# Expert biases gathered by GpSimd into six-place rings, row statistics mostly on VectorE, expert weights loaded into the first stage's buffers, constants shared between the stages

## The edit

- First stage: DVE now computes variance + 1e-5, the negated mean, the reciprocal and the mean square of the normalised row (six small operations a group); GpSimd keeps one power over a tile of eight values (both scales) and one product. bn_stats and bn_aggr move within DVE's order. ScalarE's normalisation of tile i+4 moves behind the copy of U of tile i.
- The expert weights W become a tensor shared by the first two stages. The first stage's X, WIN, acc, WSraw and step_c are views of it, and ScalarE's queue loads each half of W at the end of the first stage, when its last reader or store is done.
- A second small product gives each tile's expert on all partitions (EB), and in the second stage GpSimd gathers the biases by it, four tiles ahead, into YE with six places, in an unrolled program. ScalarE issues no bias loads any more.
- ident, own and iota are loaded once and shared; some semaphores are merged.

```diff
@@ -77,37 +77,31 @@
         RX, RN, RA = 3, 4, 2
         SW = NE + 8
         WS = sb("WS", [P, KD, D + NE])
-        WSraw = sb("WSraw", [P, KD, NSH, D])
-        WIN = sb("WIN", [P, KD, DIN])
+        X = W[:, 0, 0:RX * R * D].rearrange("p (b r d) -> p b r d", r=R, d=D)
+        WIN = W[:, 0, RX * R * D:].rearrange("p (k d) -> p k d", d=DIN)
+        acc = W[:, 1, 0:RA * R * D].rearrange("p (b r d) -> p b r d", r=R, d=D)
+        WSraw = W[:, 1, RA * R * D:RA * R * D + KD * NSH * D].rearrange("p (k n d) -> p k n d", n=NSH, d=D)
         normw = sb("normw", [P, KD])
         ebias = sb("ebias", [P, NE])
-        shift_c = sb("shift_c", [P, NSH + 1, D])
         const = sb("const", [P, D])
-        ident = sb("ident", [P, P])
         before = sb("before", [P, P])
         before16 = sb("before16", [P, P], BF16)
         ones = sb("ones", [P, P], BF16)
-        iota = sb("iota", [P, NE])
         down = sb("down", [P, 1])
         tileno = sb("tileno", [NE, NX])
-        mhalf = sb("mhalf", [P, R])
-        epsln = sb("epsln", [P, R])
-        epsrms = sb("epsrms", [P, R])
         zero = sb("zero1", [P, D])
-        X = sb("X", [P, RX, R, D])
-        bn = sb("bn", [P, R, 6])
+        bn = sb("bn", [P, 2, R, 6])
         mv = sb("mv", [P, 2, R, 2])
-        veps = sb("veps", [P, R])
-        msq = sb("msq", [P, R])
-        msqe = sb("msqe", [P, R])
-        vrms = sb("vrms", [P, R])
-        rstd = sb("rstd", [P, 2, R])
-        neg = sb("neg", [P, R])
+        both = sb("both", [P, 2, 2, R])
+        inverse = sb("inverse", [P, R])
+        scaled = sb("scaled", [P, R])
+        mhalf = sb("mhalf", [P, 2, R])
+        scale = sb("scale", [P, 3, 2, R])
+        neg = sb("neg", [P, 2, R])
         nmean = sb("nmean", [P, 2, R])
-        rrms = sb("rrms", [P, 3, R])
         XN = sb("XN", [P, RN, R, D])
+        shift_c = XN[:, RN - 1, 0:NSH + 1, :]
         XT = sb("XT", [P, 2, KD, P])
-        acc = sb("acc", [P, RA, R, D])
         sc = sb("sc", [P, 2, R, SW])
         scm = sb("scm", [P, R, NE + TOPK])
         ex = sb("ex", [P, R, NE + TOPK])
...
@@ -256,46 +250,33 @@
         @block.gpsimd
         def _(pool):
             nc.gpsimd.memset(zero[:], 0.0).then_inc(s_z, 1)
-            nc.gpsimd.memset(epsln[:], 1e-5)
-            nc.gpsimd.memset(epsrms[:], 1e-6)
             nc.gpsimd.memset(mhalf[:], -0.5).then_inc(s_pool, 1)
             pool.wait_ge(s_pool, 1)
 
-            def stats(g):
-                b = 1 + 6 * g
-                tt = nc.gpsimd.tensor_tensor
-                pool.wait_ge(s_mv, R * (g + 1))
+            def scales(g):
+
+                pool.wait_ge(s_var, 4 * (g + 1))
+                if g >= 3:
+                    pool.wait_ge(s_U, R * (g - 2))
+                nc.gpsimd.tensor_tensor(scale[:, g % 3, :, :], both[:, g % 2, :, :], mhalf[:], ALU.pow).then_inc(s_rrms, 1)
+                pool.wait_ge(s_rrms, g + 1)
                 if g >= 2:
                     pool.wait_ge(s_xn, R * (g - 1))
-                tt(veps[:], mv[:, g % 2, :, 1], epsln[:], ALU.add).then_inc(s_pool, 1)
-                tt(neg[:], zero[:, 0:R], mv[:, g % 2, :, 0], ALU.subtract).then_inc(s_pool, 1)
-                pool.wait_ge(s_pool, b + 1)
-                tt(rstd[:, g % 2, :], veps[:], mhalf[:], ALU.pow).then_inc(s_pool, 1)
-                pool.wait_ge(s_pool, b + 3)
-                tt(nmean[:, g % 2, :], neg[:], rstd[:, g % 2, :], ALU.mult).then_inc(s_rstd, 1)
-                tt(msq[:], rstd[:, g % 2, :], rstd[:, g % 2, :], ALU.mult).then_inc(s_pool, 1)
-                pool.wait_ge(s_pool, b + 4)
-                tt(msqe[:], msq[:], mv[:, g % 2, :, 1], ALU.mult).then_inc(s_pool, 1)
-                pool.wait_ge(s_pool, b + 5)
-                tt(vrms[:], msqe[:], epsrms[:], ALU.add).then_inc(s_pool, 1)
-                pool.wait_ge(s_pool, b + 6)
-                if g >= 3:
-                    pool.wait_ge(s_U, R * (g - 2))
-                tt(rrms[:, g % 3, :], vrms[:], mhalf[:], ALU.pow).then_inc(s_rrms, 1)
+                nc.gpsimd.tensor_tensor(nmean[:, g % 2, :], neg[:, g % 2, :], scale[:, g % 3, 0, :], ALU.mult).then_inc(s_rstd, 1)
 
             def scatter(g):
-                wait_apart(pool, s_pos, g + 1, s_passed)
+                wait_apart(pool, s_place, 5 * (g + 1), s_passed)
                 for r in range(R):
                     for k in range(TOPK):
                         nc.gpsimd.indirect_dma_start(
                             out=rows[:, :], out_offset=bass.IndirectOffsetOnAxis(ap=posu[:, g % RN, r, k:k + 1], axis=0),
                             in_=XN[:, g % RN, r, :], in_offset=None).then_inc(s_scat[g % RN], 16)
 
-            stats(0)
-            stats(1)
+            scales(0)
+            scales(1)
...
@@ -304,7 +285,7 @@
 
         @block.scalar
         def _(act):
-            for dst, src in ((WIN[:], t["win"]), (WSraw[:], t["ws"])):
+            for dst, src in ((WIN, t["win"]), (WSraw, t["ws"])):
                 act.dma_start(dst, src).then_inc(s_w, 16)
 
...
@@ -312,7 +293,7 @@
                 act.wait_ge(s_rstd, g + 1)
                 if r == 0 and g >= RN:
                     act.wait_ge(s_scat[g % RN], 16 * TOPK * R * (g // RN))
-                nc.scalar.activation(XN[:, g % RN, r, :], X[:, g % RX, r, :], ACT.Identity, scale=rstd[:, g % 2, r:r + 1],
+                nc.scalar.activation(XN[:, g % RN, r, :], X[:, g % RX, r, :], ACT.Identity, scale=scale[:, g % 3, 0, r:r + 1],
                                      bias=nmean[:, g % 2, r:r + 1]).then_inc(s_xn, 1)
 
             def turned(i):
...
@@ -348,14 +329,19 @@
             for i in range(NT):
                 if i + 1 < NT:
                     turned(i + 1)
-                if i + R < NT:
-                    normal(i + R)
                 if i % R == 1 and i > R:
                     exponents(i // R - 1)
                 projected(i)
+                if i + R < NT:
+                    normal(i + R)
                 if i == R * TURN + 3:
                     start_vectors()
             exponents(NGR - 1)
+            act.wait_ge(s_acc, NT)
+            act.dma_start(W[:, 0, :], t["wr"][:, 0, :]).then_inc(s_wr, 16)
+            for b in range(RA):
+                act.wait_ge(s_st[b], 16 * (NGR // RA))
+            act.dma_start(W[:, 1, :], t["wr"][:, 1, :]).then_inc(s_wr, 16)
             act.wait_ge(s_z, 1)
             zero_tails(act, 1)
             act.wait_ge(s_tst, 16 * NE)
...
@@ -423,13 +410,31 @@
             def moments(g, r):
                 if r == 0:
                     dve.wait_ge(s_x[g % RX], 16 * (g // RX + 1))
-                nc.vector.bn_stats(bn[:, r, :], X[:, g % RX, r, :]).then_inc(s_bn, 1)
+                nc.vector.bn_stats(bn[:, g % 2, r, :], X[:, g % RX, r, :]).then_inc(s_bn, 1)
 
             def mean_var(g, r):
                 if r == 0 and g >= 2:
                     dve.wait_ge(s_rrms, g - 1)
                 dve.wait_ge(s_bn, R * g + r + 1)
-                nc.vector.bn_aggr(mv[:, g % 2, r, :], bn[:, r, :]).then_inc(s_mv, 1)
+                nc.vector.bn_aggr(mv[:, g % 2, r, :], bn[:, g % 2, r, :]).then_inc(s_mv, 1)
+
+            def variances(g):
+
+                dve.wait_ge(s_mv, R * (g + 1))
+                if g >= 2:
+                    dve.wait_ge(s_rrms, g - 1)
+                var = mv[:, g % 2, :, 1]
+                nc.vector.tensor_scalar(both[:, g % 2, 0, :], var, 1e-5, None, ALU.add).then_inc(s_var, 1)
+                nc.vector.tensor_scalar(neg[:, g % 2, :], mv[:, g % 2, :, 0], -1.0, None, ALU.mult)
+                dve.wait_ge(s_var, 4 * g + 1)
+                nc.vector.reciprocal(inverse[:], both[:, g % 2, 0, :]).then_inc(s_var, 1)
+
+            def mean_squares(g):
+
+                dve.wait_ge(s_var, 4 * g + 2)
+                tt(scaled[:], mv[:, g % 2, :, 1], inverse[:], ALU.mult).then_inc(s_var, 1)
+                dve.wait_ge(s_var, 4 * g + 3)
+                nc.vector.tensor_scalar(both[:, g % 2, 1, :], scaled[:], 1e-6, None, ALU.add).then_inc(s_var, 1)
 
             def with_constant(g):
                 dve.wait_ge(s_xn, R * (g + 1))
...
@@ -559,21 +564,23 @@
                 moments(0, r)
             for r in range(R):
                 mean_var(0, r)
+            variances(0)
+            mean_squares(0)
             nc.vector.memset(mask[:, 0:2, :], 0.0)
             nc.vector.memset(pairs[:, 0:2, :], 0.0)
             nc.vector.memset(counts[:, 0, :], 0.0)
             nc.vector.memset(ones[:], 1.0)
             dve.wait_ge(s_w, 32)
...
+                if ahead and r in (1, 2):
+                    moments(g + 2, 2 * r - 2)
+                    moments(g + 2, 2 * r - 1)
                 top(g, r)
-                if g + 2 < NGR:
-                    mean_var(g + 2, r)
+                if ahead and r == 2:
+                    for c in range(R):
+                        mean_var(g + 2, c)
                 experts(g, r)
+                if ahead and r == 2:
+                    variances(g + 2)
```

(156 more changed lines are left out.)

32 lines of the change are left out of this document (11 added, 21 removed).

## What the kernel has to compute

```python
x = L0_attn_x                      # (8, 1024, 256), float32
xn = _layernorm(x)
x = x + _L0_attn_ref(xn, ...) + _L0_ffn_ref(xn, ...)

# attention part: a linear recurrence per channel (512 channels, 16 states)
h = _rmsnorm(x, norm_w)
u = h @ Win + b_in
u = conv_general_dilated(u, conv_w, causal, 4 taps, per channel) + conv_b
def step(hc, u_t):
    hc = einsum('bdr,drs->bds', hc, A) + u_t[:, :, None] * Bv[None]
    y = einsum('bds,ds->bd', hc, Cv)
    return (hc, y)
return y @ Wout + b_out + res

# mixture part: 16 experts, 2 of them for each row, 2 shared ones
s = softmax(einsum('bsd,ed->bse', u, centroids) + expert_biases)
topk_vals, topk_idx = top_k(s, 2)
routed = sum over the two of topk_vals * (u @ Wr[e].T + br[e])
shared = (einsum('bsd,eod->bso', u, Ws) + sum(bs)) / N_s
return u + routed + shared
```

## Where the time went without the edit

| | us |
|---|---|
| time, median of 3 runs (lowest to highest) | 1201.07 (1198.92 to 1202.87) |
| the profiled execution: time, span of its trace | 1198.93, 1197.1 |
| PE, DVE, ACT, POOL busy, of the span | 972.5 (81%), 611.0 (51%), 465.3 (39%), 546.4 (46%) |
| first stage, from the start | 264.4 |
| second stage's first instruction on TensorE | 281.1 |
| last add into YE of the second stage begins | 766.5 |

### Profiler output for the unedited kernel

How to read it: one execution, slowest core, us unless ns; L and a number is a source line. 1 busy time by engine, 2 the same in 40 slices (tenths; PEclk the granted TensorE clock), 3 DMA queues, 4 the chain that set the end, 5 groups by cost and what they waited for, 6 DMA issues and landing times. The chain is left out here.

```text
span 1197.1 us, 28586 instructions
## 1 busy us (share of the span) xinstructions
PE 972.5 (81%) x7692; PEld 712.9 (60%) x7693; DVE 611.0 (51%) x1801; ACT 465.3 (39%) x1408; POOL 546.4 (46%) x577
## 2 busy tenths in 40 slices
PE   5987889905788788878888888548999999898897
PEld 3544545503566666656666666446777776687775
DVE  4777566534464546464646464404454444455454
ACT  4778778801212121212121212111333332476664
POOL 3588787751212131313131313142656563577776
PEclk9989999956989898999898989856999999799999
DMA  7344444446554556464646465763565561577676
GB/s 222 121 140 141 146 150 142 139 160 221 151 168 136 170 138 191 134 202 133 194 133 193 135 195 135 182 139 88 131 174 128 155 147 41 144 213 205 198 202 179
DMA packets 195891, 189.16 MB, mean 158 GB/s; under 512 B 70436, under 2 KB 170292, under 8 KB 195508
## 3 DMA queue, kind: packets, MB, share of 16 engines
q1 hardware_dynamic: 161076, 129.67, 36.9%
q0 software_dynamic: 12288, 33.57, 9.4%
q10 hardware_dynamic: 22464, 25.18, 8.3%
HBM read 109.70 MB, written 78.65 MB: 157 GB/s over the span
## 5 line engine op out<-in xcount | busy, mean ns | idle before, releaser
L1045 PE MATMUL psYE<-W,XTE 128*128 x576 | 176.9, 434 | 74.2 <-ACT XTE L929 69.5
L929 ACT ACTIVATE XTE<-psXE 128x256 f32<-128x256 f32 x144 | 55.1, 383 | 332.9 <-DMA results<-YE 142.8
L1045 PEld LDWEIGHTS psYE<-W,XTE 128*128 128x128 f32 x576 | 106.6, 206 | 113.3 <-issue 101.7
L863 POOL TENSOR_TENSOR DT<-XR,own 128x512 f32<-128x512 f32 x80 | 84.9, 1062 | 168.9 <-ACT XR L909 168.9
L290 POOL DMA_INDIRECT rows<-XN,posu x128 | 131.1, 1024 | 37.5 <-issue 37.2
L1583 POOL DMA_INDIRECT G<-results,pos x128 | 126.3, 987 | 39.6 <-issue 38.7
L1614 PE MATMUL psO<-WO,YT 128*128 128x256 f32 x512 | 125.3, 388 | 13.3 <-DVE O L1677 12.3
L389 PE MATMUL psU<-WIN,XT 128*128 128x512 f32 x256 | 126.9, 620 | 0.0
L330 ACT ACTIVATE U<-psU,rrms 64x256 f32<-64x256 f32 x256 | 119.3, 466 | 12.1 <-PE psU L389 9.4
L1018 DVE TENSOR_TENSOR YE<-psYE,YE 128x256 f32<-128x256 f32 x144 | 60.5, 420 | 122.0 <-PE psYE L1045 121.2
L863 POOL TENSOR_TENSOR DT<-A1T,own 128x512 f32<-128x512 f32 x16 | 17.0, 1063 | 213.7 <-DVE Dsq L1009 168.8
(11 more groups left out here) (184 smaller groups left out, 1708.8 us busy)
## 6 DMA issues: line engine op xcount, KB each, us to landing
XE<-rows SPq DMA_DIRECT2D x144, 128.0 KB, 2.6
YE<-in_br ACTq DMA_DIRECT2D x144, 128.0 KB, 3.3
results<-YE SPq DMA_DIRECT2D x144, 128.0 KB, 2.5
DL<-stash_d SPq DMA_DIRECT2D x16, 1024.0 KB, 5.6
stash_d<-Dsq SPq DMA_DIRECT2D x48, 256.0 KB, 2.3
X<-in_x SPq DMA_DIRECT2D x16, 512.0 KB, 5.1
partial<-acc SPq DMA_DIRECT2D x16, 512.0 KB, 3.3
TM<-responses SPq DMA_DIRECT2D x32, 256.0 KB, 6.2
```

The costliest lines, as they stand in the source:

```text
L863: return eng.tensor_tensor(out.rearrange("p j (c s) -> p j c s", c=CG), compact.unsqueeze(2).to_broadcast([P, GB, CG, NST]), own[:].unsque ...
L1045: last = nc.tensor.matmul(psY[q][:], XTE[:, q, k, :], W[:, k, bass.ds(col, D)], start=(k == 0), stop=(k == KD - 1))
```

## Measured

Change in run time: -8.0%.

| | before | after |
|---|---|---|
| time, median (lowest to highest), us | 1199.99 (1194.22 to 1202.87) | 1103.34 (1103.02 to 1107.84) |
| ratio after / before, 95% interval | | 0.9196 (0.9166 to 0.9225) |
| time of the profiled execution, us | 1198.93 | 1103.46 |
| second stage's first instruction, us from the start | 264.6 | 246.8 |
| its first matmul on TensorE | 281.2 | 253.7 |

By stretches of the two profiled executions, the first stage became 17.8 us shorter, the start of the second 9.7 us (16.6 to 6.9), the second stage 62.1 us (485.3 to 423.2) and all behind it 5.9 us (430.6 to 424.7): 95.5 us in all.

The account below looks back on a forecast made before the run. It took the expert stage as held by a loop through ScalarE's queue, the first by a full GpSimd. Gains 55 + 21 + 9 + 2 = 87 us, shaved slightly for a lower clock, gave 1117 us, range 1090 to 1152.

Parts of the forecast that it names:

- 55 us: Expert stage: with biases on GpSimd, four tiles ahead in six places, the wait goes; gain taken as 55 us.
- a ceiling of some 70 us of idle TensorE: Expert stage: TensorE busy 343.62 of 415.50 us, so the loop can give back at most about 70 us.
- The rival of slower: Expert stage: gathers of 1.3 us between GpSimd's spreads delay 96 level pieces, +125 us, about 1295 us; chance of slower 0.04.
- the wait for a store goes: Expert stage: ScalarE lost 135.1 us to bias loads awaiting stores, TensorE 65.6 us waiting for XTE; this wait goes.
- The 17 us: First stage: less GpSimd work frees 1.2 to 2.4 us in each of 14 groups; TensorE soon limits; 17 us taken.
- "price of both" powers: First stage, GpSimd: one power over eight values replaces two over four, perhaps costing as much as both.
- the 4 us for scatters that no longer queue behind a backlog: End of first stage: the last scatters no longer queue behind a backlog on GpSimd, 4 us more.
- Forecast 9 us for loading the expert weights early: Between the stages, 16.7 us with TensorE idle: weights loaded under the last scatters leave row loads and start-up, 9 us gained.
- the 2 guessed for the shared constants: Constants loaded once and shared give 2 us, stated as a guess.
- The 3 us added for a lower clock: Whole kernel: the summed gain was shaved slightly because a busier TensorE would be granted a lower clock.

## Looking back

### Why the prediction was right, and which of its steps missed

**Where the gain came from.** The main cause of the 96.7 us (1199.99 to 1103.34, ratio 0.9196) is the bias load of the expert stage: 62.1 us of the 95.5 us by which the trace became shorter. It waited in ScalarE's in-order program for a store to land, with the copies that TensorE needs behind it. With the biases back on ScalarE's queue and three places of YE (the buffer that takes bias and product), all else as in the kernel after, the stage took 485.4 us as before instead of 423.2, and the kernel 1167.87 us. The prediction saw this wait and took 55 us for it, under a ceiling of some 70 us of idle TensorE; the stage gained 62.1 us. The size came near partly by luck, for the 62.1 us are not all idle time given back. By the profile's count TensorE's idle time in the stage fell from 84.2 to 42.9 us, 41.3 us, and its busy time from 401.11 to 380.35 us, which the ceiling left out. The mean product with an expert's weights took 411 ns on TensorE instead of 434; what shortened it no run separates.

**What of the bias change did it.** The prediction named the two parts, another engine and a deeper ring (more places, filled further ahead), in one breath. The runs part them. With the loads kept on ScalarE's queue but four tiles ahead in six places the stage took 426.4 us and the kernel 1108.76 us, so depth alone gives 59.0 us: ScalarE's waits for stores fell from 160.6 us in 63 waits to 58.4 us in 21. With GpSimd gathers two tiles ahead in three places it took 444.0 us and the kernel 1126.83 us, 41.4 us. A load into one of three places waits for the store of the tile just before, which the same slot has hardly issued; into one of six, four ahead, for the store of two tiles back. The rewrite for GpSimd was thus worth 3 to 5 us beside the deeper ring (3.2 us by the stage, 5.4 us by the kernel's medians, with intervals that overlap). Places and lead were always changed together, so no run says which of these two counts. The Trainium skill's page "DMA: Bandwidth & Descriptors", section "Issuing engine by pattern", says that transfers issued by sync and scalar are generally faster and those of GpSimd generally more flexible. The transfers agree as far as the traces show them: with six places a load issued by ScalarE landed 3.6 us after its issue at the median, and a gather by GpSimd 4.0 us, in the run with the weights loaded late, the only trace with that time. The kernel's time does not follow, 1108.76 us with ScalarE's loads against 1103.34 us: in neither kernel does VectorE's add wait for the bias.

**The rival of slower.** It was feared that gathers of 1.3 us between GpSimd's spreads would hold each of 96 level pieces, 125 us in all. Such waits exist, but TensorE waited for GpSimd's spread DT only 28.0 us in 6 waits. With GpSimd's gathers in three places it became 41.9 us in 9. The prediction also said that the wait for a store goes. It left ScalarE, but GpSimd took it over, 116.5 us in 54 waits ahead of its spreads, beside 241.91 us of work in 423.30 us. That fits how little the move adds to the depth: with six places on ScalarE's queue TensorE still waited 29.9 us for XTE and not for DT, with six on GpSimd 28.0 us for DT and 1.0 us for XTE.

**The first stage.** Forecast 21 us, 17 of them from less work on GpSimd and 4 from its last scatters; measured 17.8. The sum came near by luck, since both terms missed. The 17 us were too large: with the row statistics put back on GpSimd a group grew from 12.48 to 13.55 us, 1.07 us where 1.2 to 2.4 us had been forecast, the stage by 9.2 us and the kernel by 11.4 us to 1114.75. The "price of both" powers, which the prediction allowed for, came nearly true: one power over eight values takes 1.67 us, two over four 1.0 us each. The other miss is the 4 us for scatters that no longer queue behind a backlog: they measured nothing. The last group's places were ready at 222.2 us and its scatters still started only at 231.6, 9.4 us later (before: 240.8 and 249.9), and from TensorE's last projection to the last scatter it is 22.6 us, before 22.4. GpSimd at 12.48 us a group is still full, so the backlog at the end stayed. The main loop itself lost 18.5 us (last projection at 217.9 instead of 236.4).

The remaining 8.6 us of the first stage's gain are not assigned to a part by any run. The traces place most of them in GpSimd all the same: between the kernel before and the one with the statistics put back, 128 scatters went from 131.1 to 127.0 us, the variance steps from 5.2 to 3.2 and the products of the mean from 4.8 to 4.0, 6.9 us for the same instructions. What shortened them is open. ScalarE's new order is not it by itself: with the old order the kernel took 1099.01 us at the same ratio, 0.9194. The moved bn_stats (VectorE had waited 29.9 us for X in 13 waits, and now does not from 30 to 225 us) is a candidate that was not tried. TensorE's granted clock in the steady stretch is 1.00 of full speed after and was 0.96 before, which may be a part or a consequence.

**Between the stages.** Forecast 9 us for loading the expert weights early, measured 9.7. With the weights loaded at the start of the second stage again, TensorE's start moved from 6.9 to 17.9 us behind the stage's first instruction, at 322 GB/s, and the kernel took 1111.46 us (ratio 0.9305).

**The small terms.** Behind the expert stage 5.9 us came instead of the 2 guessed for the shared constants. Of these, 2.2 us lie at the start of the last stage, where the load of ident (the identity matrix) went: 17.4 to 15.2 us between GpSimd's last write of YB and its first gather into G. In the six other kernels with the same last stage this gap took 13.7 to 16.2 us. The rest is spread thinly, and within what one execution of each shows; no run put the constants back. The 3 us added for a lower clock were wrong in sign: the mean granted clock rose from 0.913 to 0.932 of full speed, although TensorE was busier. With that, the larger second stage and the larger last term, the 1117 us forecast stands 13.7 us above the 1103.34 us measured.

### What to carry to other kernels

When one engine's program both issues a load and makes the copies that the bottleneck needs, look at which store the load's buffer waits for. Here, letting it wait for the store of two tiles back instead of one, with three more places, gave more (59.0 us) than moving the load to another engine (41.4 us), and it is a far smaller edit; the two did not add up. After such a change, look for where the same wait went: it may be harmless in an engine with slack, or reach the bottleneck by another path.

### What the runs showed of the hardware

- On GpSimd, the power over 128x4 values took 1.0 us and over 128x8 1.67 us, while most of its plain operations on 128x4 took 0.20 us. An estimate from the two: some 0.17 us for each value of a partition and 0.33 us beside.
- One indirect DMA of 128 rows of 1 KB took GpSimd 0.97 us and 0.3 us up to the next, in the scatters of the first stage (median 0.970) as in the gathers of biases (0.983).
- The stores of YE took 2.5 us to land before and 3.5 us after at the median, when the DMA share of the second stage rose from 0.54 to 0.68. With six places on ScalarE's queue they took 2.7 us, with three places and GpSimd's gathers 2.6 us, both at a share of 0.63. So gathers beside the stores do not make them slower by themselves; what did in the kernel after is open.
